# An engine-order mutex, a second output buffer and one resident weight tile in a recurrent + FP4 feed-forward kernel

## What was changed

Three edits. `TR.set_mutex((V, SC))` makes every VectorE operation wait for all ScalarE operations issued earlier in the program, and every ScalarE operation wait for all earlier VectorE operations; ScalarE's DMA issues are not part of the pair. The quantized tiles of the first two stages go by turns to `Qout` and `Qout2`. `wdq_sl` holds all 22 row blocks of the down weights and is loaded once, in the first token tile, instead of 11 blocks in each of 32 halves.

```diff
--- before.py
+++ after.py
@@ -190,7 +190,7 @@
     GQ.watermark = G.watermark
     SCQ.watermark = SC.watermark
     OQ.watermark = SC.watermark
-    pass
+    TR.set_mutex((V, SC))
 
     TPOSE = object()
     vop = lambda b, r=(), w=(): TR.op(V, b, r, w)
@@ -330,9 +330,10 @@
         sop(lambda: nc.scalar.copy(xnb[:, :], xnf[:, :]), r=[xnf], w=[xnb])
         dma_sc(lambda i=i: nc.scalar.dma_start(xnbf_d.ap()[128 * i:128 * (i + 1), :],
                                                xnb[:, :]), r=[xnb], w=[xnbf_d])
-        quant(xnf[:, 0:D], xnf, D, Qout[:, 0:D], Qout)
-        dma_sc(lambda i=i: nc.scalar.dma_start(xq_d.ap()[128 * i:128 * (i + 1), :],
-                                               Qout[:, 0:D]), r=[Qout], w=[xq_d])
+        qb_ = Qout if i % 2 == 0 else Qout2
+        quant(xnf[:, 0:D], xnf, D, qb_[:, 0:D], qb_)
+        dma_sc(lambda i=i, qb_=qb_: nc.scalar.dma_start(xq_d.ap()[128 * i:128 * (i + 1), :],
+                                               qb_[:, 0:D]), r=[qb_], w=[xq_d])
 
     fence()
     for j in range(NCh):
@@ -352,10 +353,11 @@
             for hh in range(nh):
                 w0 = (rowW // nh) * hh
                 ww = rowW // nh
-                quant(wn[:, w0:w0 + ww], wn, ww, Qout[:, 0:ww], Qout)
-                dma_sc(lambda wq_dr=wq_dr, c=c, w0=w0, ww=ww:
+                qb_ = Qout if (c + hh) % 2 == 0 else Qout2
+                quant(wn[:, w0:w0 + ww], wn, ww, qb_[:, 0:ww], qb_)
+                dma_sc(lambda wq_dr=wq_dr, c=c, w0=w0, ww=ww, qb_=qb_:
                        nc.scalar.dma_start(wq_dr.ap()[128 * c:128 * (c + 1), w0:w0 + ww],
-                                           Qout[:, 0:ww]), r=[Qout], w=[wq_dr])
+                                           qb_[:, 0:ww]), r=[qb_], w=[wq_dr])
 
     es1.close()
 
@@ -563,7 +565,7 @@
     wuT = [sb5(f"wuT{j}", [128, NF], BF16) for j in range(NCh)]
     woT = [sb5(f"woT{j}", [128, D], BF16) for j in range(NCh)]
     wdT_st = sb5("wdT_st", [128, D], BF16)
-    wdq_sl = sb5("wdq_sl", [128, (NNC // 2) * D], BF16)
+    wdq_sl = sb5("wdq_sl", [128, NNC * D], BF16)
     xqT_sl = [sb5("xqT_A", [128, NCh, 128], BF16), sb5("xqT_B", [128, NCh, 128], BF16)]
     nrm_sl = [sb5("nrm_A", [128, NCh, 128], BF16), sb5("nrm_B", [128, NCh, 128], BF16)]
     x_sl = [sb5("x_slA", [128, D]), sb5("x_slB", [128, D])]
@@ -608,11 +610,11 @@
                r=[normed_d], w=[nr_b])
         dma_sy(lambda i=i, xx=xx: nc.sync.dma_start(xx[:, :], x_h.ap()[t0:t0 + 128, :]),
                w=[xx])
+        if i == 0:
+            dma_sy(lambda: nc.sync.dma_start(wdq_sl[:, :], wdqT_d.ap()[:, :]),
+                   r=[wdqT_d], w=[wdq_sl])
         for hh in range(2):
             n0 = NHF * hh
-            dma_sy(lambda hh=hh: nc.sync.dma_start(
-                       wdq_sl[:, :], wdqT_d.ap()[:, (NNC // 2) * D * hh:(NNC // 2) * D * (hh + 1)]),
-                   r=[wdqT_d], w=[wdq_sl])
             for fj in range(NCh):
                 for (a, b) in NSL:
                     top(lambda fj=fj, a=a, b=b, xq_b=xq_b, n0=n0:
@@ -640,8 +642,8 @@
                 for (a, b) in ((0, 512), (512, 1024)):
                     top(lambda pj=pj, nj=nj, a=a, b=b:
                         nc.tensor.matmul(down_ps()[:, a:b], Qout2[:, 128 * pj:128 * (pj + 1)],
-                                         wdq_sl.ap().rearrange("p (n q) -> p n q", n=NNC // 2)
-                                         [:, pj, a:b],
+                                         wdq_sl.ap().rearrange("p (n q) -> p n q", n=NNC)
+                                         [:, nj, a:b],
                                          start=(nj == 0), stop=(nj == NNC - 1)),
                         r=[Qout2, wdq_sl], w=[PC])
         sop(lambda: nc.scalar.activation(X1[:, 0:D], down_ps(), AF.Silu), r=[PC], w=[X1])
```

## The program it belongs to

```python
xn = _layernorm(x)
# recurrent branch
shifted = pad(xn[:, :-1], one row of zeros in front)
xr, xk, xv = (xn * m + shifted * (1 - m) for m in (mix_r, mix_k, mix_v))
r, k, v = xr @ W_r.T, xk @ W_k.T, xv @ W_v.T
# scan over time: a, b carry; out = (e1*a + e2*v) / (e1 + e2 + EPS)
rwkv = sigmoid(r) * wkv
s = groupnorm(rwkv) @ W_o.T
# feed-forward branch, q = fp4_quant_dequant (blocks of 16 along the last axis)
gate, up = q(xn) @ q(w_gate).T, q(xn) @ q(w_up).T        # 1024 -> 2816
g = silu(q(silu(gate) * up) @ q(w_down).T)               # 2816 -> 1024
out = x + s * g
```

## Baseline

| what | value |
|---|---|
| measured time, median of 2 runs (lowest to highest) | 7589.3 us (7587.6 to 7591.0) |
| the profiled execution's own time | 7586.7 us |
| span of the slowest core / of all cores | 7585.5 us / 7579.8 to 7585.5 us |
| granted TensorE clock, every core | 1.0 |
| VectorE busy | 4435.4 us (58%) |
| TensorE matmuls busy | 1854.5 us (24%) |
| ScalarE busy | 240.6 us (3%), 248 instructions |
| DMA traffic of the core | 252.95 MB, mean 33 GB/s |
| loads of `wdq_sl` | 32, 2816 KB each, 11.2 us from issue to landing |

### Its profile

The page is one execution under the profiler, slowest core; times in us unless marked ns, Lnnn a source line. Parts: engine busy times, 40 slices in busy tenths (PEclk is TensorE's granted clock), DMA queues, the critical chain, the costliest instruction groups (busy, mean ns, idle before and its releaser), DMA issues. The chain is left out here.

```text
span 7585.5 us, 26870 instructions; the slowest of 8 cores (7579.8 to 7585.5 us)
## 1 busy us (share of the span) xinstructions
PE 1854.5 (24%) x3619; PEld 344.6 (5%) x3619; DVE 4435.4 (58%) x6733; ACT 240.6 (3%) x248; POOL 0.2 (0%) x4
## 2 busy tenths in 40 slices
PE   0000000000000002343232034444444444444444
PEld 0000000000000000000000000000000000000000
DVE  7885888888888876677776013333333333333333
ACT  0000000000000000000000000000000000000000
POOL 0000000000000000000000000000000000000000
DMA  1002000000000001000001521100111111111110
GB/s 32 28 25 61 25 25 22 24 25 25 22 32 31 24 22 35 21 11 11 13 4 39 116 78 39 39 30 27 39 39 39 39 39 39 39 39 39 39 39 18
DMA packets 204125, 252.95 MB, mean 33 GB/s; under 512 B 141748, under 2 KB 166324, under 8 KB 198836
## 3 DMA queue, kind: packets, MB, share of 16 engines
q1 hardware_dynamic: 180628, 198.79, 8.6%
q10 hardware_dynamic: 23328, 52.44, 1.8%
HBM read 173.08 MB, written 52.43 MB: 30 GB/s over the span
## 5 line engine op out<-in xcount | busy, mean ns | idle before, releaser
L260 DVE COPY X<-Qb 128x64 f32<-128x64 f32 (+1 forms) x3456 | 802.5, 232 | 366.6 <-DVE X L260 15.4
L432 PE MATMUL PA<-xrT,wsl_r 128*128 128x512 bf16 x256 | 149.8, 585 | 3526.9 <-ACT wsl_r L417 3491.0
L285 DVE TENSOR_TENSOR X<-X,junkw 128x1024 f32<-128x1024 f32 (+1 forms) x648 | 909.3, 1403 | 68.8 <-DVE junkw L282 1.8
L630 DVE TENSOR_TENSOR X<-X,PB 128x1408 f32<-128x1408 f32 x32 | 51.9, 1621 | 1485.3 <-PE PB L625 1205.8
L282 DVE TENSOR_SCALAR junkw<-X 128x1024 f32<-128x1024 f32 (+1 forms) x648 | 506.6, 782 | 61.3 <-DVE X L285 5.1
L642 PE MATMUL PC<-wdq_sl,Qout 128*128 128x512 bf16 x704 | 410.8, 583 | 156.3 <-ACT Qout L637 55.6
L634 PE MATMUL PA<-ident,Qout 128*128 128x128 bf16 x352 | 92.8, 264 | 1395.2 <-DVE Qout L294 1347.2
L654 DVE TENSOR_TENSOR X<-X,PB 128x1024 f32<-128x1024 f32 x16 | 19.5, 1221 | 543.8 <-PE PB L651 543.8
L619 PE MATMUL PA<-wgT,xqT_A 128*128 128x512 bf16 (+1 forms) x384 | 216.5, 564 | 335.1 <-DMA xqT_A<-xqT_d 296.8
L625 PE MATMUL PB<-wuT,xqT_B 128*128 128x512 bf16 (+1 forms) x384 | 216.6, 564 | 38.3 <-PE PB L625 3.6
L625 PE MATMUL PB<-wuT,xqT_A 128*128 128x512 bf16 (+1 forms) x384 | 216.6, 564 | 38.3 <-PE PB L625 2.4
(11 more groups left out here) (137 smaller groups left out, 2152.8 us busy)
## 6 DMA issues: line engine op xcount, KB each, us to landing
wdq_sl<-wdqT_d SPq DMA_DIRECT2D x32, 2816.0 KB, 11.2
out<-X ACTq DMA_DIRECT2D x16, 512.0 KB, 2.7
wnatA<-wg SPq DMA_DIRECT2D x11, 512.0 KB, 3.3
wnatB<-wg SPq DMA_DIRECT2D x11, 512.0 KB, 3.3
wgq_d<-Qout ACTq DMA_DIRECT2D x22, 256.0 KB, 2.0
wnatA<-wu SPq DMA_DIRECT2D x11, 512.0 KB, 3.3
wnatB<-wu SPq DMA_DIRECT2D x11, 512.0 KB, 3.3
wuq_d<-Qout ACTq DMA_DIRECT2D x22, 256.0 KB, 2.0
```

The costliest lines, as they stand in the source:

```text
L260: vop(lambda j=j: nc.vector.tensor_copy(bass.AP(dst, j, [[dw, 128], [16, nblk]]), src[:, 0:nblk]), r=[src], w=[dst])
L285: vop(lambda: nc.vector.tensor_add(X3[:, 0:W_], X3[:, 0:W_], junkw[:, 0:W_]), r=[X3, junkw], w=[X3])
L432: nc.tensor.matmul(pst()[:, 512 * nsl:512 * (nsl + 1)], wb.ap().rearrange("p (f q) -> p f q", f=NCh)[:, fj, :], xsrc[fj][:, t0 + 512 * nsl ...
```

## Forecast, written ahead of the run

VectorE's chain was taken to set the time in layer norm and recurrence, except waiting for matmuls at new channel groups; feed-forward engines already alternate. 30 + 30 + 45 = +105 us gave 7694 us, 1.4% slower, range 7665 to 7725 us.

## Measured

The edit cost 1.5% of the run time.

The changed kernel took 7699.6 us (median; 7699.1 to 7702.2) against 7588.0 us (7586.5 to 7591.0) of the kernel before in the same measurement: ratio 1.0147, 95% interval 1.0135 to 1.016. It is 1.5% slower. The profiled execution's slowest core spans 7700.7 us, at a granted clock of 1.0 on every core.

A forecast was written before the change was run, and what follows sets the result against it.

The forecast's parts named there:

- The layer norm stage: Layer norm: square starts after the reduction (+0.7 us), cast stands before the quant chain (+1.1 us); about 1.9 us per tile, 30 us.
- The recurrence between two halves: Inside a channel group: reduction, square, reduction, cast line up singly, sigmoid's exponential no longer hides; +3.7 us for 8 groups, 30 us.
- The recurrence at a new channel group: Weight casts wait for memset and multiply, delaying matmuls about 4.4 us; exponential adds 1.2 us; +5.6 us for 8 groups, 45 us.
- The feed-forward stage: Feed-forward: engines already work strictly one after another, so every new wait is on work already finished; 0 us.
- The weight tile kept in place: Down matmuls waited for ScalarE's copy and each other, never the weight load; 31 fewer loads give about nothing.
- The second output buffer: Output stores of quantized tiles: a store has the whole next quant chain to finish, so the buffer gives about nothing.
- The case against: Recurrence: second half's matmuls no longer hidden behind VectorE's chain, 10 us in each of 8 groups, 7775 us; slower beyond 2%: 0.05.

## Review

### Why the prediction was right

The main cause: the mutex between VectorE and ScalarE made them take turns in the two stages where they had overlapped on the path that sets the time. Put alone on the kernel before, it gave 7701.9 us, against 7699.6 us for the whole change and 7587.5 us without it; the other two edits alone gave 7585.8 us (ratio 0.9999, interval 0.999 to 1.0008). Forecast were 7694 us; the time was 7699.6 us. The mechanism and the two stages were the ones forecast; three terms of the sum came out a little small, and one that was put at nothing gave 3.5 us back.

- **The layer norm stage, forecast +1.9 us per tile, 30 us.** Measured: 40.79 against 38.72 us per tile, 33 us for 16. The square stands behind the 1.21 us reduction that it ran beside, and the quant chain behind the 1.04 us cast that it ran beside. These two cost 1.86 us per tile, 30 us for 16, with the mutex put alone on the kernel before: the forecast's size, though its two parts, 0.7 and 1.1 us, make 1.8. The other 0.21 us per tile come with the buffer edits only where the mutex is there too, as a longer idle time of VectorE inside the quant chain (0.46 instead of 0.23 us once per tile); the forecast had no term for them, and their cause is open.
- **The recurrence between two halves, forecast +3.7 us, 30 us.** Measured 10.53 against 6.27 us in the trace, +4.26 us, and 34.7 us over the eight groups (the first two add 4.5 and 4.6). The order of the work was the one forecast. Up to the multiply that needs the first exponential the delay is 2.96 us, and the second exponential, which no longer hides beside that multiply, adds 1.30. The term was 0.5 us short. Every change of engine leaves 0.09 to 0.30 us in which both stand (by the trace's gaps between the end of one and the start of the other); the forecast does not list these gaps, so how much of the 0.5 us they are is not shown. ScalarE's own operations follow each other faster than they last: before, the two exponentials start 0.92 us apart and last 1.02 us each, and with the multiply between them that gain is gone. The Trainium skill's page "ScalarE: Activation LUTs" (What ACT_TABLE_LOAD costs) says that activations back to back overlap by about 93 ns; the trace agrees, with 0.10 us.
- **The recurrence at a new channel group, forecast +5.6 us for 8 groups, 45 us.** Measured 46.78 against 40.74 us, +6.04 us. But it applies to 7 starts: the first group's casts wait for the weights' load, and from there to the same addition only 1.3 us come on top (38.18 against 36.87 us). The last group's end, up to the group norm, adds 4.0 us instead (14.70 against 10.74 us). That eight times 5.6 came so close to 42 + 1 + 4 us is in part luck. In sum, 35 + 42 + 1 + 4 = 82 us, which is what the stage measures, where 75 were forecast.
- **Where an overlap lies decides its price, not the number of waits.** With the mutex kept and the exponential moved ahead of the multiply, 32 waits went and 14.0 us of the recurrence came back: 1.30 us where it now hides behind matmuls, 0.38 us where it does not. With the weight casts moved ahead of a memset and a multiply, one wait went and 12.3 us came back, since TensorE started 1.8 us earlier in 7 groups. Ahead of the feed-forward stage 113 operations newly wait for the other engine, by the count of the kernel's own dependency tracker. A fixed price of 1.04 us for each, which fits the total, would have given 33 us in the first case and nothing in the second.
- **The feed-forward stage, forecast 0 us from the mutex.** Right: 196.89 us per tile before and with the mutex alone. There TensorE, ScalarE and VectorE hand the half tile round (ScalarE and VectorE each wait over 700 us for TensorE in ten token tiles, with and without the change), so what the mutex makes an operation wait for has ended before its input is there. The Trainium skill's page "Trainium Architecture — The Big Picture" (What this means for kernel authors) says that engines are independent unless a semaphore is put between them; here the waits for data had already made the engines take turns, and in the other two stages the mutex was what did (32 and 82 us with it alone).
- **The weight tile kept in place, forecast about nothing.** 86.5 MB fewer are moved (252.95 to 166.48 MB), and the small loads that had queued beside it land in 3.0 instead of 12.2 us, but no engine had waited for either once the token tiles ran. What came back is 0.23 us per token tile, 3.5 us in all, seen with the mutex and without it; the measured times do not resolve it. It is the price of waits that were already satisfied: TensorE has one wait fewer in 31 of the 32 halves, and in exactly these the time from ScalarE's copy to the first down matmul is 0.145 us, against 0.25 us in the one half that still waits for a load and in all 32 before. That is 0.105 us each, 3.3 of the 3.5 us. The forecast's reading, that the down matmuls never waited for the load, holds for what ended the wait, not for its price.
- **The second output buffer, forecast nothing.** Right without the mutex: the layer norm tile took 38.69 us with both buffer edits and 38.72 before. In the stage that quantizes weights it holds with the mutex too, 2193.1 us after and 2193.2 before. A 256 KB store lands in 2.0 us, and the next quant chain takes over 30 us before it writes its output. The exception is the 0.21 us per layer norm tile told above.
- **The case against, 10 us in each of 8 groups if the second half's matmuls came out from behind VectorE's chain.** It did not happen. The multiply that needs them waited for TensorE 8 times in 16, the first halves, and in the second halves for ScalarE's exponential alone (13.2 us in 8 times). In the group timed here TensorE had finished them at 3658.45 us, 27 us before that multiply started (3685.54), although they started behind the exponential. The 7775 us of this case should read 7774, 80 us above the forecast.

The errors of size: layer norm +3 us (all of it from the part that the mutex alone does not give), between the halves +4.7 us, group starts and ends +2.6 us, feed-forward -3.5 us, together some 7 us. The measured times grew by 111.6 us where 105 were forecast, 6.6 us more. Forecast and measured time lie only 5.6 us apart because the kernel before took 7588.0 us in this measurement and 7589.3 in the one that the forecast started from. That the layer norm's and the feed-forward's misses nearly cancel is luck.

### What to carry to other kernels

A blanket order between two engines cost here, at each place where they overlapped on the path, about the length of the overlap plus the change of engine (0.7 us for the square that had run 0.6 us beside a reduction, 1.3 us for an exponential of 1.0 us that had been hidden); where the data already makes them alternate, it cost nothing. So list the overlaps in the timeline by place and price each one; a count of waits says little. If the order must stay, program order is the remedy: put the operations of one engine side by side, and ahead of whatever a third engine is waiting for. A load that ends no wait can be removed for its traffic; in time it gave back 0.1 us for each wait on it, 3 us of 7700.

### What was not expected of the hardware

That an adjacent pair on one engine is cheaper than the sum of its parts was not in the forecast. A change of engine is not free even when the other one stands ready: 0.09 us from VectorE to ScalarE (3515.73 to 3515.82), 0.10 us from ScalarE to VectorE after the square (3516.88 to 3516.98), 0.30 us from VectorE's small copy to the first exponential (3519.70 to 3520.00) and 0.25 us from that exponential to the multiply (3521.02 to 3521.27), against ScalarE's next operation starting 0.10 us before the last one has ended. The long gap before that multiply is no effect of the mutex: it was 0.24 us before as well (3450.18 to 3450.42), and after the second exponential it is 0.11 us (3523.60 to 3523.71).

A wait that is already satisfied is not free either. TensorE started 0.105 us later behind ScalarE's copy in each half in which it also had a load to wait for that had landed long ago: 0.25 against 0.145 us.
